# Blank matmuls in the first batch's own attention, and a later first weight split

## What was changed

The tile `zero` is now cleared by VectorE as its first instruction instead of by GpSimd, with a semaphore of its own, for which TensorE and the load of the expert weights wait. In the steps of the first batch's stage A TensorE does between 2 and 14 matmuls of that tile (128 x 128 weights, 512 columns, f16) ahead of the step's own waits; they write a bank that nothing reads before it is written anew. In HEAD the first W stands behind `B.max7`, beside the second, instead of behind `B.max1`.

```diff
-    A.low B.max0 B.max1 W A.qk B.max2 B.max3 B.max4 B.max5 A.v B.max6 B.max7 W A.k_features B.max8 B.max9
+    A.low B.max0 B.max1 A.qk B.max2 B.max3 B.max4 B.max5 A.v B.max6 B.max7 W W A.k_features B.max8 B.max9
...
-            sp.wait_ge(presets, PRESETS)
+            sp.wait_ge(zero_ready, 1)
             for e in EXPERT_LOADS[1]:
...
+            blank = zero[:].bitcast(F16)
+
+            def blanks(b, n):
+
+                for _ in range(n if b == 0 else 0):
+                    nc.tensor.matmul(psc[0][:], blank[:, 0:128], blank, start=True, stop=True)
+
             def a_qk(b, p):
                 first = b == 0
+                if first:
+                    pe.wait_ge(zero_ready, 1)
+                blanks(b, 10)
...
             def a_k_features(b, p):
+                blanks(b, 14)
...
             def a_read(b, p):
+                blanks(b, 3)
...
             def a_normalize(b, p):
+                blanks(b, 3)
...
             def a_turn(b, p):
+                blanks(b, 3)
...
             def a_output(b, p):
+                blanks(b, 2)
...
             def a_pack(b, p):
+                blanks(b, 14)
...
+            nc.vector.memset(zero[:], 0.0).then_inc(zero_ready, 1)
             nc.vector.memset(kp_all[96:128].bitcast(F32), 0.0).then_inc(vector_presets, 1)
...
-                    (zero[:], 0.0), (qs[:, :, 96:128], 0.0),
+                    (qs[:, :, 96:128], 0.0),
```

More of the change, by code:

```diff
@@ L297, in build @@
         tables_done = sem("tables_done")
-        zeroed = sem("zeroed")
+        zeroed, zero_ready = sem("zeroed"), sem("zero_ready")
         scattered = sem("scattered")
@@ L360, in build @@
         shift_row = sem("shift_row")
-        PRESETS, VECTOR_PRESETS = 11, 3
+        PRESETS, VECTOR_PRESETS = 10, 3
         def max_banks(b):
```

## What the kernel has to compute

```python
q = feature_map(split(x @ Wq.T + bq), orf)      # exp(x @ orf.T - |x|^2), per head
k = feature_map(split(x @ Wk.T + bk), orf)
v = split(x @ Wv.T + bv)
kv = einsum('nlm,nld->nmd', k, v); ksum = sum(k, axis=1)
out = einsum('nlm,nmd->nld', q, [kv, ksum])
x = layernorm(x + (out[..., :-1] / out[..., -1:]) @ Wo.T + bo)
...
energy = where(mask == 0, -inf, q @ ctx.T)       # softmax over 375 rows, 16 heads
x = layernorm(x + (softmax(energy / 16) @ ctx) @ fc_w.T + fc_b)
...
h = einsum('nh,ehd->end', x, up_proj)
hidden = silu(h[..., :D]) * h[..., D:]
x = layernorm(x + einsum('ne,enh->nh', gate, einsum('end,edh->enh', hidden, down_proj)))
```

## Where the time went without the edit

| what | before |
|---|---|
| time, median of 3 | 324.72 us (324.43 to 324.86) |
| the profiled execution: time, span | 324.63 us, 322.4 us |
| TensorE matmul busy | 277.3 us, 86% |
| VectorE busy | 216.4 us, 67% |
| ScalarE busy | 179.3 us, 56% |
| GpSimd busy | 117.1 us, 36% |
| chain that ended last | TensorE 46%, issue 20%, VectorE 19%, GpSimd 9%, ScalarE 3% |
| mean granted TensorE clock | 0.94 |

### Profiler output for the unedited kernel

One profiled execution on the slowest core, in us unless ns is written; L12 is line 12 of the kernel. 1 busy time (PEld: TensorE's weight loads), 2 busy tenths in 40 slices (PEclk: granted clock), 3 DMA queues, 4 the chain that ended last, 5 costly groups with the idle time before them and its releaser, 6 DMA issues.

```text
span 322.4 us, 8332 instructions
## 1 busy us (share of the span) xinstructions
PE 277.3 (86%) x2942; PEld 204.1 (63%) x2942; DVE 216.4 (67%) x581; ACT 179.3 (56%) x388; POOL 117.1 (36%) x168
## 2 busy tenths in 40 slices
PE   4473888999999999999999998779999998988782
PEld 4342757656667667667667775546566766887671
DVE  4503681484696696696696698836788464599985
ACT  1431736757775875876876873755445865331330
POOL 8431150303344244244244687510010000288762
PEclk9685597999999999999999999779999999999997
DMA  7529410059389088089282042221232221123211
GB/s 245 203 67 337 157 33 3 3 121 325 54 244 250 6 240 250 9 248 301 50 241 61 31 140 76 55 71 36 78 98 84 82 68 51 35 59 88 56 47 43
DMA packets 27737, 37.45 MB, mean 116 GB/s; under 512 B 3441, under 2 KB 23345, under 8 KB 27697
## 3 DMA queue, kind: packets, MB, share of 16 engines
q1 hardware_dynamic: 26290, 33.95, 35.6%
q0 software_dynamic: 1152, 2.75, 2.9%
q10 hardware_dynamic: 256, 0.23, 0.3%
HBM read 20.54 MB, written 11.73 MB: 100 GB/s over the span
## 4 chain that ended last, share of the span: by engine, by line
PE 46%; issue 20%; DVE 19%; POOL 9%; ACT 3%; DMA 1%; POOLq 0%; SPq 0%; DVEq 0%; ACTq 0%
DVE mx L1057 6%; PE pa L491 5%; PE ppv L613 4%; PE pu L590 4%; PE ps L626 4%; PE pu L722 3%; PE pa L563 2%; PE pa L540 2%; PE pa L511 2%; POOL grouped L1389 2%; DVE wex_l L1289 2%; PE pa L529 2%; PE pu L769 2%; PE pu L599 2%; PE pd L789 2%
## 5 line engine op out<-in xcount | busy, mean ns | idle before, releaser
L1057 DVE TENSOR_REDUCE mx<-pu 112x1 f32<-112x375 f32 x112 | 56.4, 540 | 8.1 <-PE pu L590 7.9
L885 ACT ACTIVATE pr<-ps 125x448 f32<-125x448 f32 x96 | 47.5, 543 | 10.3 <-PE ps L626 8.0
L590 PE MATMUL pu<-kp,qp 128*112 128x375 f16 x112 | 34.1, 356 | 6.5 <-DVE mx L1057 4.6
L626 PE MATMUL ps<-qp,kp 128*125 128x224 f16 x192 | 32.0, 279 | 2.1 <-ACT pr L885 1.8
L1329 POOL TENSOR_SCALAR kf<-kf 128x512 f32<-128x512 f32 x16 | 16.3, 1016 | 35.9 <-ACT kf L836 35.3
L626 PEld LDWEIGHTS ps<-qp,kp 128*125 128x125 f16 x192 | 20.6, 141 | 11.3 <-ACT pr L885 6.0
L590 PEld LDWEIGHTS pu<-kp,qp 128*112 128x112 f16 x112 | 14.1, 133 | 21.1 <-DVE mx L1057 14.6
L613 PE MATMUL ppv<-pr,vx 125*17 125x112 f32 x768 | 26.8, 272 | 0.0
L1377 POOL TENSOR_TENSOR hd_l<-hd,hd_h 128x224 f16<-128x224 f32 x16 | 10.3, 653 | 42.4 <-ACT hd_h L928 42.1
L1349 POOL TENSOR_TENSOR kc_l<-kc,kc_h 128x750 f16<-128x750 f32 x8 | 12.5, 1558 | 34.9 <-ACT kc_h L829 34.8
L491 PE MATMUL pa<-x_both_in,wqk 128*128 128x112 f32 x128 | 18.8, 310 | 4.2 <-DMA wqk<-in_w_q 4.2
(11 more groups left out here) (218 smaller groups left out, 694.3 us busy)
## 6 DMA issues: line engine op xcount, KB each, us to landing
grouped<-zero SPq DMA_DIRECT2D x9, 768.0 KB, 9.5
wex<-in_w_experts SPq DMA_DIRECT2D x8, 768.0 KB, 6.5
vx<-in_ctx_rows SPq DMA_DIRECT2D x8, 408.0 KB, 3.2
kc<-in_ctx_cols SPq DMA_DIRECT2D x8, 375.0 KB, 8.5
kp<-kc_h SPq DMA_DIRECT2D x64, 46.9 KB, 4.4
xb<-grouped SPq DMA_DIRECT2D x18, 128.0 KB, 2.0
grouped<-ys SPq DMA_DIRECT2D x18, 128.0 KB, 1.7
x_both_in<-in_x_both SPq DMA_DIRECT2D x8, 240.0 KB, 9.0
```

The lines of the kernel that those rows point to most:

```text
L590: nc.tensor.matmul(max_banks(b)[h % 2][0:T, 0:S2], qp[:, p, h // 2, h % 2], kp[:, p, h // 2], start=True, stop=True).then_inc(max_mm.sem, 1)
L626: mm = nc.tensor.matmul(psc[u % 2][0:CH, n * 2 * T:(n + 1) * 2 * T], kp[:, p, 2 * q + n, c * CH:(c + 1) * CH], qp[:, p, 2 * q + n].rearran ...
L885: nc.scalar.activation(pr[:, u % NP], psc[u % 2][0:CH, 0:4 * T], ACT.Exp, scale=1.0 / 16.0).then_inc(p_ready.sem, 1)
L1057: nc.vector.tensor_reduce(mx[:, h:h + 1], max_banks(b)[h % 2][0:T, 0:S2], AX_X, ALU.max).then_inc(max_ready.sem, 1)
```

## A guess before measuring

The prediction took the first batch's serial attention chain, with TensorE at the lower clock, as the bound where the change acts; 4.6 - 0.3 = 4.3 us gained gave 320.4 us, range 318.0 to 322.8 us.

## On the chip

The kernel now needs 0.51% less time.

Over 20 runs of each kernel the changed one took 322.94 us (320.06 to 325.09) against 324.41 us (322.57 to 326.64) of the kernel before: ratio 0.9949, 95% interval 0.9931 to 0.9968. That is faster by about 1.65 us (0.0051 x 324.41), where 4.3 us were forecast, and the time lies just above the forecast range. The ratio leaves out one run of the changed kernel (325.09 us) that counted as slow; the two medians differ by 1.47 us.

A forecast was written before the change was run, and what follows sets the result against it.

The forecast's parts named there:

- the sum: First batch's attention: 4.6 us won by three groups of matmuls at 2.4 GHz, less 0.3 us of overrun, giving 4.3 us.
- A burst of 14: Ahead of the first batch's feature map and packing: estimated 3.2 us, 0.23 us per blank, fitting waits of about 4 us.
- the bursts of two and three: Short groups of blanks in the first batch's attention: they just fit, with an estimated 0.3 us over in all.
- The rival that the blanks would run at 1.2 GHz: Blanks take about 0.46 us each, long bursts overrun by 4.5 us, short by 2; about 331 us; chance of slower 0.08.
- the feature map: First batch's eight feature-map matmuls, 3.72 us against 1.73 in a later batch: the path loses 2.0 us at 2.4 GHz.
- the projection: First batch's output projection, 2.03 us: the path loses 1.0 us, estimated as half, if TensorE stays at 2.4 GHz.
- the second batch's query and key matmuls: Sixteen matmuls that VectorE awaits, 3.40 us against 1.77 later: the path loses 1.6 us at 2.4 GHz.
- Behind this stretch TensorE is busy nearly throughout, so the gain should reach the end.: After the first batch's attention: the whole 4.3 us won there should show in the kernel's end time.
- The moved split ... I count it as zero: First weight split, moved later: still costs VectorE 1.78 us, but after maxima that feed nothing urgent, so counted as zero.
- The mask, not TensorE, holds VectorE: Kernel start: VectorE is held by the mask, so the ten blanks there win nothing.

## Review

### Why the prediction was wrong

**The direction and the mechanism held; that the sum came out is in part luck.** The forecast was that the blanks fit into TensorE's waits, keep it at 2.4 GHz, and so shorten the first batch's path by 4.3 us. TensorE's timeline of the changed kernel has for the long bursts:

```profile
1.19 4.37 PE L487 MATMUL ps<-zero 128*128 128x512 f16 x10 [1.19 <-DVE zero L1310]
...
8.59 3.19 PE L487 MATMUL ps<-zero 128*128 128x512 f16 x14
...
24.33 3.19 PE L487 MATMUL ps<-zero 128*128 128x512 f16 x14
```

A burst of 14 took 3.19 us, 0.23 us for one, as estimated, and ended within its gap; the bursts of two and three cost the path about 0.1 us in all, not 0.3. The rival that the blanks would run at 1.2 GHz came true only for the ten at the very start (4.37 us, 0.44 us for one), where nothing on the path waited for them; the clock row of the profile reads full speed there all the same, so it does not show this slow start. Four of the five profiled executions with these blanks began the first batch's packing at 28.28 us and one at 29.41 us; the three without them at 29.97 to 31.04 us. In the two profiled executions that the sum was about, VectorE's last step on the first batch's maxima went from 48.46 to 44.11 us: 4.35 us, against 4.3 us in the sum. But errors in the terms cancelled: the feature map gave 1.38 us and not 2.0, since GpSimd's step on `kf` came to end last there and the whole path began 0.39 us later; the projection gave 0.92 us (1.0 forecast) and the second batch's query and key matmuls 1.61 us (1.6 forecast); the packing and the first two maxima, which the sum had left out, gave 0.71 us, and 0.26 us were lost again among the maxima.

**The step that failed: "Behind this stretch TensorE is busy nearly throughout, so the gain should reach the end."** The main cause of the small gain is that the blanks move and shorten TensorE's low-clock stretches and do not do away with them: the mean granted clock rose from 0.950 to 0.966 (20 runs each), some 10 us of low clock fewer, where the sum went by a profile with 27 us of it in the head alone. Right behind the maxima the clock of the changed kernel fell to 0.50 from 43 to 53 us, and the next piece of work (the negation of the maxima to the second batch's packing) took 13.63 us. The kernel before took 12.11 us there with a shorter low stretch; four executions that had the clock at 1.00 there, one of the kernel before with 17 blanks added late in the run and three of the changed kernel with further blanks, took 11.08 or 11.09 us. So 1.52 of the 4.35 us were gone at once. TensorE had been left waiting for VectorE there: two weight splits in a row (3.33 us) and maxima of about 0.5 us each, for which TensorE needs 0.17 us. With 13 more blanks in those waits the ratio to the kernel before was 0.9917 (0.9891 to 0.9944) against 0.9949 (0.9931 to 0.9968), and the mean granted clock 0.979 to 0.988 in its six runs, against 0.954 to 0.982. The intervals overlap, so the size of that part is not settled; the cost of the low clock in the piece itself is. The wait alone does not decide where the clock falls: in another execution of the same head, with blanks added only behind 199 us, the clock stayed at 1.00 through this wait and was at 0.50 from 30 to 33 us instead.

**The size of the term was read from one execution.** The profiled kernel before had 27 us of low clock in its first 52 us, summed from windows of 2 us, and the sum took the slow matmuls in it as what the kernel always pays. The clock row of its page (slices of 8.06 us) shows where they lie:

```profile
PEclk9685597999999999999999999779999999999997
```

With blanks added only behind 199 us, the same unchanged head came to its second packing at 57.46 us, not 60.57, because the low stretches fell elsewhere. The changed kernel's head came there at 57.74 us in one execution and at 56.55 us in another. Two and two are few, but the difference of their means, 1.9 us, is close to the 1.65 us that were timed, and 4.35 us was the difference of a bad place and a good one. The mean granted clock of all the runs says the same. The 0.950 of the kernel before (20 runs timed beside the experiments) and the 0.966 of the changed one are, by (1 - clock) x 2 x span, some 32 and 22 us of low clock: 10 us fewer, where the profiled pair (0.940 and 0.971) has some 20 us fewer. With 17 blanks added late in the run of either kernel, six runs each had 0.965 and 0.986, some 22 and 9 us by the same formula; in the two profiled ones of these 6 to 7 us lie at the very end of the span and none between 60 us and there. So an estimate for the head is some 15 us of low clock on average in the kernel before, where the profile that the sum was read from had 27, and some 3 us in the changed one; the two ratios then differ by 0.0036, or 1.2 us.

The Trainium skill, in "TensorE: Matmul & The Clock Gate", section "What's actually happening", says that the throttled clock is the default and activity releases it, and that the count of slow first matmuls differs between runs of one kernel. The traces here agree, and show it for later stretches too: the same head lost the clock at 42.9 us in one execution and at 30 us in another.

**The late part of the profile misleads.** In the profiled pair another 1.88 us went between the last output projection and the first expert block's turn (16.80 to 18.68 us), again under a clock of 0.50. It is not the change's: with 17 blanks added there the kernel before came to 0.9908 and the changed kernel to 0.9872 of the time before, about the same 0.8 to 0.9% on either, and 15.95 or 15.96 us for that piece. The 0.9% are some 3.0 us, and the profiled kernel before lost only 0.84 of them in that piece (16.80 against 15.96 us), so its one profile shows too little there, as it shows too much in the head.

**"The moved split ... I count it as zero" was wrong, both ways.** With the blanks and the split in its old place the kernel took 0.9990 (0.9962 to 1.0017) of the time before: ScalarE and VectorE came to the split before the weights had landed at 34.05 us, VectorE stood idle for 4.06 us, and the second batch's sums started at 37.24 us, no earlier than before (37.04). With the split moved and no blanks it took 1.0103 (1.0061 to 1.0146): the old place was a free one so long as TensorE was slow, and the new one put 3.33 us of splits on the path, of which 1.11 us came through in its profile up to the end of the maxima; the rest lies mostly in pieces with a low clock. Only the two together won anything clear of the noise.

**"The mask, not TensorE, holds VectorE" at the start was half right.** It is VectorE's mask step that the path waits for, and not TensorE, but the end of that step follows GpSimd's fill of one row of `kp` (5.09 us). The fill starts when VectorE's clears are done; with the clear of `zero` added ahead of them it began at 5.23 us in place of 4.84, and the mask step ended 0.39 us later, at the end of a path on which the feature map waits. So the change also paid 0.39 us, which the sum had not.

### What to carry to other kernels

In this kernel gaps filled with blank matmuls did not keep the clock up beyond later places where TensorE waits; before pricing such a fill, follow the path to the next of these places and look what then runs at 1.2 GHz. Where low-clock stretches are on the path, read their cost from several executions, since one profile shows one draw. When a wait gets shorter, look at what else was running in it free of charge, and whether the data that is now wanted sooner has landed.

### What the runs showed of the hardware that was not expected

**The place of the low clock.** Runs of one kernel differ by 4 to 5 us (320.06 to 325.09 us for the changed one), and within 20 runs of the kernel before and 20 of the changed one the longer runs tend to be those with the lower mean clock (correlation 0.7 in both, of time with low-clock time).

**VectorE's mask step ends a fixed time behind GpSimd's fill.** VectorE's timeline, first of the kernel before and then of the changed kernel:

```profile
7.71 3.80 DVE L1300 TENSOR_SCALAR mask_h<-wex 1x3000 f16<-1x3000 int32 x1 [2.99 <-DMA wex<-in_mask]
...
6.79 5.11 DVE L1317 TENSOR_SCALAR mask_h<-wex 1x3000 f16<-1x3000 int32 x1 [1.67 <-DMA wex<-in_mask]
```

and GpSimd's, in the same order:

```profile
4.84 5.09 POOL L1416 MEMSET kp<- 1x6000 f16 x1 [0.19 <-DVE v L1296]
...
5.23 5.09 POOL L1433 MEMSET kp<- 1x6000 f16 x1 [0.95 <-DVE v L1313]
```

The step started between 6.79 and 7.76 us in the eight profiled executions and took between 3.80 and 5.11 us, but it always ended about 1.6 us after GpSimd's fill: near 11.5 us with the fill over at 9.93, and near 11.9 us with the fill over at 10.32. It looks as if VectorE made no headway under the fill; that was read from the times and not tried by itself. The Trainium skill, in "SBUF — State Buffer", section "Terms", says that VectorE and GpSimd take turns at a shared pair of ports, held for a whole instruction, and that the loser blocks fully. The times here agree: of the 5.11 us of the changed kernel's step only the last 1.6 lie behind the fill. That this step uses the shared pair is not shown by a run.
